# CIN and tower, 512 samples on one core: pairs from four-field blocks, two gather buffers and an unrolled program

## The chip, the cores and the metric

One core of a Trainium2 chip runs the whole program. The metric is the device time of one execution in microseconds (us): the median of three runs before the change is 319.7 us (319.02 to 319.84). Lower is better.

## The reference

For each of 512 samples, 39 fields are looked up in 39 tables (rows of 16 fp32 numbers). Two CIN layers follow: the products of all pairs of rows, element by element over the 16 positions, are summed with weights to 128 channels; the outputs, summed over the 16 positions, and 16 dense numbers go through a tower 272 -> 512 -> 256 -> 1.

```python
e = jnp.stack([tbl_0[ids[:, 0]], ..., tbl_38[ids[:, 38]]], axis=1)      # 512 x 39 x 16
for W in (W0, W1):                                                      # 128 x (39*39), 128 x (128*39)
    inter = (x[:, :, None, :] * x_emb[:, None, :, :]).reshape(B, last * F, D)
    x = jnp.einsum('bid,hi->bhd', inter, W)
    outs.append(x.sum(axis=-1))
h = jnp.concatenate([z, dense_ctx], axis=1)
h = jnp.maximum(h @ W_top1 + b_top1, 0.0)
h = jnp.maximum(h @ W_top2 + b_top2, 0.0)
y = h @ W_top3
```

Since a pair (i, j) and a pair (j, i) give the same product, the first layer needs 780 products and not 1521, with the two weights added.

## The kernel before

The samples are done in four tiles of 128, and each tile in four columns of 32 samples: 32 samples times 16 positions are the 512 columns of a matmul. So there are 16 columns in all.

**Look-up.** GpSimd (POOL) issues an indirect DMA for each field and tile, 156 in all (`look_up`, L309 to 327), in three parts of 13 fields for a tile. There is one buffer `emb`. From the second tile on, each part waits until the part before it in that buffer has been split (`emb_lo_done`), copies its 13 columns of indices to `idx` (L318), waits for that, and issues 13 gathers from `idx`.

**Splitting and turning.** Products are made exact to fp32 by splitting numbers into a high fp32r part (ScalarE, ACT) and the rest (VectorE, DVE). For `emb` these are `emb_split` parts; TensorE (PE) transposes them (`transpose_emb`, L361) when all three parts are there, and ACT moves the result to `embT` (78 rows: high and low of 39 fields).

**First layer.** PE picks fields for 128 rows of pairs with selector matmuls. One selection is the base of each row (`base_rows`, L369), which ACT copies to SBUF (`take_base`); six more are the partners (`partners`, L402), left in PSUM, and one smaller one (L405) holds the 12 pairs over. That is 8 selections for a column block. DVE multiplies the partners, two selections at a time, by the base (`multiply`, L755: one input in PSUM, one in SBUF). ACT rounds the products to `prod_hi` (`products_hi`), DVE subtracts (`products_lo`, both inputs in SBUF), and PE multiplies with the weights in three passes (`main`, L421 to 423, and L425 for the pairs over). `take_x1` moves the 128 x 512 sum to SBUF.

**Second layer.** x1 is transposed (`transpose_x1`), split (`take_x1T`), and multiplied by a block-diagonal arrangement of the embeddings (`gram`, L443 to 445), which 8 small DMAs of SP for each column build in `e_diag`. ACT writes each of the four results of a column to `gram_sb` (`take_gram`). When a tile is whole, `layer2` (L453) sums over 39 fields in 39 fp32 matmuls, in five pieces spread over the next tile.

**Order.** Each engine runs the instructions of `do_tile` in a fixed order, with semaphores between them; tiles 2 to 4 come partly out of a loop (`Fori`) whose body ends with the last tile's tail. In the body the transposes of the next tile's embeddings stand after the first of the four steps of the last column, so what is left of that column, the grams of the last columns and `layer2` come behind them on PE:

```python
if n == -4:
    emb_rows(tile, -1)
    if not last:
        for q in range(4):
            transpose_emb(tile, q)
```

The last tile ends with its grams, `tower1` on the first 384 samples, `layer2` whole, `tower2`, and a short tower in fp32 for the last 128 samples (`h1_late`, `h2_late`).

## Time and profile before

| | |
|---|---|
| median of 3 runs | 319.7 us (319.02 to 319.84) |
| span of the profiled execution | 317.2 us |
| PE busy | 217.7 us (69%) |
| DVE busy | 169.2 us (53%) |
| ACT busy | 157.9 us (50%) |
| POOL busy | 171.7 us (54%), of it 156 gathers 168.7 us |
| chain that ended last | POOL 40%, PE 29%, issue 17%, ACT 7%, DVE 3% |
| PE in 40 slices | 0000000588987069999943999999199999969996 |

The profile gives no time of its own for the profiled execution beyond its span of 317.2 us; the run times lie 2.5 us above it at the median, for what lies around the span. The first seven slices, 55 us, have no PE work, and after 227 us POOL is idle. A busy share is an average over stages, so the row of slices and the chain say more here than the shares do. Matmuls overlap in the pipe, so their mean times exceed the distance from one to the next.

### The profile page before, as it was taken

The page shows a single profiled execution, that of the slowest core. Times are in us where ns is not written, and L with a number is a line of the kernel's source. Part 1 is how long each engine was busy: PE and PEld are TensorE (multiplying, and loading weights), DVE is VectorE, ACT ScalarE, POOL GpSimd, SP SyncE. Part 2 cuts the span into 40 slices and gives each one's busy share as a digit, 9 for nine tenths or more (in the row PEclk, how much of TensorE's full clock was granted, in tenths as well). Part 3 has the DMA queues.
Part 4 walks back from the last instruction along what each step waited for, and adds up shares of the span by engine and source line. Part 5 has one row for each costly group of instructions (what it writes and reads, how often), then busy time and mean ns, then how long its engine had stood idle before and what let it go on. Part 6 is the DMA issues. An engine that isn't in the chain of part 4 may idle for free.

```text
span 317.2 us, 3944 instructions
## 1 busy us (share of the span) xinstructions
PE 217.7 (69%) x1224; PEld 185.0 (58%) x1224; DVE 169.2 (53%) x198; ACT 157.9 (50%) x245; POOL 171.7 (54%) x169
## 2 busy tenths in 40 slices
PE   0000000588987069999943999999199999969996
PEld 0000000455666057889842878998187899859994
DVE  7910000088785049986723588757269975854300
ACT  1200000535455078973543889256298934789412
POOL 5877777777877778778777877877400000000000
PEclk9999999999599769999985799999789999999999
DMA  7930000001121111011120101111110001020000
GB/s 216 382 95 6 6 7 6 7 6 11 20 28 21 15 18 15 5 25 14 19 27 9 23 5 16 16 25 13 19 20 0 10 10 20 6 33 5 2 0 0
DMA packets 26232, 9.37 MB, mean 30 GB/s; under 512 B 22174, under 2 KB 25310, under 8 KB 26093
## 3 DMA queue, kind: packets, MB, share of 16 engines
q1 hardware_dynamic: 21229, 7.96, 10.4%
q0 software_dynamic: 4992, 1.29, 5.3%
q8 instruction: 5, 0.08, 0.1%
q14 instruction: 6, 0.05, 0.1%
HBM read 6.67 MB, written 0.00 MB: 21 GB/s over the span
## 4 chain that ended last, share of the span: by engine, by line
POOL 40%; PE 29%; issue 17%; ACT 7%; DVE 3%; DMA 2%; POOLq 1%; ACTq 0%; DVEq 0%
POOL emb L324 39%; PE gz_ps L453 8%; ACT gram_sb L578 4%; PE x_ps L421 3%; PE x_ps L422 2%; PE x_ps L423 2%; PE sel_ps L402 2%; DMA emb<-tbl_dram,idx 1%; PE gz_ps L361 1%; PE gz_ps L443 1%; DVE prod L755 1%; PE gz_ps L445 1%; PE gz_ps L444 1%; DVE prod_lo L737 1%; ACT embT L578 1%
## 5 line engine op out<-in xcount | busy, mean ns | idle before, releaser
L324 POOL DMA_INDIRECT emb<-tbl_dram,idx x117 | 128.2, 1096 | 40.2 <-issue 32.6
L737 DVE TENSOR_TENSOR prod_lo<-prod,prod_hi 128x1024 fp32r<-128x1024 f32 x48 | 58.6, 1221 | 26.4 <-ACT prod_hi L578 24.2
L361 PE MATMUL gz_ps<-ident_sb,emb_split 128*78 128x128 f32 x48 | 11.6, 411 | 86.7 <-DVE emb_split L737 86.7
L578 ACT ACTIVATE prod_hi<-prod 128x1024 fp32r<-128x1024 f32 x64 | 60.5, 946 | 17.4 <-DVE prod L755 16.6
L755 DVE TENSOR_TENSOR prod<-sel_ps,base_sb 128x1024 f32<-128x1024 f32 x48 | 58.4, 1219 | 15.5 <-PE sel_ps L402 14.5
L361 PEld LDWEIGHTS gz_ps<-ident_sb,emb_split 128*78 128x78 f32 x48 | 8.2, 180 | 88.2 <-issue 87.1
L324 POOL DMA_INDIRECT emb<-tbl_dram,ids_sb x39 | 40.5, 1038 | 14.3 <-issue 11.6
L421 PE MATMUL x_ps<-prod_hi,w_hi 128*128 128x512 f32 x96 | 41.1, 428 | 4.6 <-DVE prod_lo L737 2.6
L578 ACT ACTIVATE gram_sb<-gz_ps 128x320 f32<-128x320 f32 x64 | 42.6, 774 | 2.6 <-PE gz_ps L445 2.6
L737 DVE TENSOR_TENSOR emb_split<-emb,emb_split 128x208 f32<-128x208 f32 x12 | 4.2, 374 | 71.9 <-ACT emb_split L578 71.9
L422 PE MATMUL x_ps<-prod_lo,w_hi 128*128 128x512 f32 x96 | 39.5, 411 | 0.0
L423 PE MATMUL x_ps<-prod_hi,w_lo 128*128 128x512 f32 x96 | 39.2, 408 | 0.0
L578 ACT ACTIVATE emb_split<-emb 128x208 fp32r<-128x208 f32 x12 | 4.2, 380 | 69.4 <-DMA emb<-tbl_dram,ids_sb 41.8
L453 PEld LDWEIGHTS gz_ps<-gram_sb,w_sb 128*128 128x128 f32 x312 | 37.1, 192 | 2.7 <-ACT gram_sb L578 1.7
L453 PE MATMUL gz_ps<-gram_sb,w_sb 128*128 128x128 f32 x312 | 37.7, 276 | 0.5 <-ACT gram_sb L578 0.3
L402 PE MATMUL sel_ps<-embT,sel_r 78*128 78x512 f32 x96 | 34.7, 446 | 0.7 <-DVE prod L755 0.5
L421 PEld LDWEIGHTS x_ps<-prod_hi,w_hi 128*128 128x128 f32 x96 | 19.1, 199 | 11.8 <-ACT x_sb L578 4.9
L423 PEld LDWEIGHTS x_ps<-prod_hi,w_lo 128*128 128x128 f32 x96 | 19.1, 199 | 4.6
L422 PEld LDWEIGHTS x_ps<-prod_lo,w_hi 128*128 128x128 f32 x96 | 19.4, 202 | 3.7
L443 PE MATMUL gz_ps<-e_diag,x1T_hi 128*128 128x320 f32 x64 | 20.2, 316 | 1.4 <-DVE x1T_lo L737 1.4
L444 PE MATMUL gz_ps<-e_diag,x1T_hi 128*128 128x320 f32 x64 | 19.8, 309 | 0.0
L445 PE MATMUL gz_ps<-e_diag,x1T_lo 128*128 128x320 f32 x64 | 19.8, 309 | 0.0
(89 smaller groups left out, 288.0 us busy)
## 6 DMA issues: line engine op xcount, KB each, us to landing
w_sb<-w_dram SPq DMA_DIRECT2D x1, 2496.0 KB
e_diag<-e_rows SPq DMA_DIRECT2D x128, 19.5 KB, 2.0
emb<-tbl_dram,idx POOLq DMA_INDIRECT x117
wt_sb<-wt_dram SPq DMA_DIRECT2D x2, 512.0 KB, 12.6
emb<-tbl_dram,ids_sb POOLq DMA_INDIRECT x39
prod<-w0a_dram SPq DMA_DIRECT2D x1, 448.0 KB
prod<-w0b_dram SPq DMA_DIRECT2D x1, 448.0 KB
prod<-sel_dram SPq DMA_DIRECT2D x1, 312.0 KB
```

Source lines behind the costliest of these rows:

```text
L324: pool.indirect_dma_start(emb[:, f * D:(f + 1) * D], None, tables[f], bass.IndirectOffsetOnAxis(ap=rows_of[:, f:f + 1], axis=0),).then_inc ...
L361: mm = nc.tensor.transpose(emb_ps(q)[0:SPLIT, k * P:(k + 1) * P], emb_split[:, :, 4 * q + k], ident_sb[:, :])
L402: mm = nc.tensor.matmul(sel_ps[s % 2][:, a, :], selector(1 + 2 * s + a), column(c), start=True, stop=True)
L421: nc.tensor.matmul(x1_ps[:, :], w0_hi[:, k, :], hi, start=(k == 0), stop=False)
L422: nc.tensor.matmul(x1_ps[:, :], w0_hi[:, k, :], lo, start=False, stop=False)
L423: mm = nc.tensor.matmul(x1_ps[:, :], w0_lo[:, k, :], hi, start=False, stop=False)
L443: nc.tensor.matmul(o, x1T_hi[:, c % COLS, g, :], e_hi, start=True, stop=False)
L444: nc.tensor.matmul(o, x1T_hi[:, c % COLS, g, :], e_lo, start=False, stop=False)
L453: mm = nc.tensor.matmul(z_ps[:, 0:P], w1_sb[:, j, :], gram_sb[:, j, :], start=(j == 0), stop=(j == F - 1))
L578: return nc.scalar.activation(o, i, ACT.Copy)
L737: return nc.vector.tensor_tensor(o, whole, hi, ALU.subtract)
L755: nc.vector.tensor_tensor(prod[:, s, :, :], sel_ps[s % 2][:, :, :], base, ALU.mult).then_inc(mult_done, 1)
```

## The change

It rewrites the program without loops, all 16 columns written out in order on each engine.

- **Look-up.** `emb` has two buffers. POOL gathers straight from `ids_sb`, without a copy of indices. A tile's parts wait for the same part of the tile before to have landed, and from the third tile on for the split of two tiles earlier.
- **First layer.** The 128 rows hold blocks of four fields, whose six pairs give the 768 products (`blocks_of_fields`; rows that would repeat a pair have weight 0). So a column block has 5 selections: 4 fields and the 34 pairs over (`select`, `select_left`). ACT copies three of the four fields to SBUF (`take_fields`, 1024 and 512 columns). DVE forms the six products in three instructions (`products`): 1024 and 512 columns from `xs` alone, and 1536 from the fourth field in PSUM and `xs`. The high and low parts are made for 1536 columns at a time. The pairs over take 102 rows.
- **Second layer.** The grams of a column come one column later, two results to an ACT instruction of 640 elements (`take_gram`), with one `x1T` buffer. `gram_sb` has two buffers, and `layer2` runs in bursts of 13 matmuls at the columns in `BURST_OF`, summed by DVE (`take_z`).
- **Turning.** The transposes of the next tile stand in the third column of each tile, behind the selections and the products of the fourth. Half of them is evacuated by DVE.
- **End.** `tower1(0)`, `tower1(1)`, the grams of the last column, `tower1(2)`, `tower1(3)`, `layer2`, `tower2(1)`, the late tower, `tower2(0)`.

The core of the diff:

```diff
-        emb = sb("emb", [P, F * D])
+        emb = sb("emb", [P, 2, F * D])
+        xs = sb("xs", [P, 2, SEG, 512])
+        prod = sb("prod", [P, 2, SEG, 512])
+        left = sb("left", [LEFT_ROWS, 512])
...
-            def look_up(tile):
-
+            for t in range(TILES):
                 for p in range(PARTS):
-                    if tile is None:
-                        rows_of = ids_sb
-                    else:
-                        rows_of = idx
-
-                        pool.wait_ge(emb_lo_done, tile * PARTS + (p + 1))
-                        nc.gpsimd.tensor_copy(idx[:, p * PF:(p + 1) * PF],
-                                              ids_sb[:, bass.ds((tile + 1) * F + p * PF, PF)]).then_inc(idx_ready, 1)
-
-                        pool.wait_ge(idx_ready, tile * PARTS + (p + 1))
-                        pool.sem_inc(look_up_begun, 1)
+                    if t >= 1:
+                        pool.wait_ge(looked_up[p], 16 * PF * t)
+                    if t >= 2:
+                        pool.wait_ge(emb_lo_done, PARTS * (t - 2) + p + 1)
                     for f in range(p * PF, (p + 1) * PF):
                         pool.indirect_dma_start(
-                            emb[:, f * D:(f + 1) * D], None, tables[f],
-                            bass.IndirectOffsetOnAxis(ap=rows_of[:, f:f + 1], axis=0),
+                            emb[:, t % 2, f * D:(f + 1) * D], None, tables[f],
+                            bass.IndirectOffsetOnAxis(ap=ids_sb[:, t * F + f:t * F + f + 1], axis=0),
                         ).then_inc(looked_up[p], 16)
-
-            look_up(None)
-            with pool.Fori(0, TILES - 1) as u:
-                look_up(u)
...
+            def select(c, i):
+
+                if c % COLS == 0:
+                    pe.wait_ge(embT_done, 2 * (c // COLS + 1))
+                elif i == 0:
+                    pe.wait_ge(left_mult_done, c)
+                else:
+                    pe.wait_ge(mult_done[1], c)
+                if i == 0 and c - 2 in BURST_OF:
+                    pe.wait_ge(z_taken, takes(*BURST_OF[c - 2]))
+                for a in range(2):
+                    k = 2 * i + a
+                    mm = nc.tensor.matmul(sel_ps[i][:, a, :], sel_r[:, k * P:(k + 1) * P],
+                                          samples(c % COLS * CB, CB), start=True, stop=True)
+                mm.then_inc(sel_done[i], 1)
...
-            def do_tile(tile):
...
+            for s in range(N):
+                more = s + 1 < N
+                turning = s % COLS == COLS - 1
+                if turning:
+                    main(s, 0)
+                if more:
+                    select(s + 1, 0)
+                    select(s + 1, 1)
+                if not turning:
+                    main(s, 0)
+                if s > 0:
+                    gram(s - 1, 0)
+                main(s, 1)
+                if more:
+                    select_left(s + 1)
+                main_left(s)
+                if s > 0:
+                    gram(s - 1, 1)
+                if more:
+                    emb_rows(s + 1)
+                if s % COLS == COLS - 2 and s + 2 < N:
+                    turn_emb(s // COLS + 1)
+                if s in BURST_OF:
+                    t, b = BURST_OF[s]
+                    if b == 0:
+                        pe.wait_ge(w1_in, 16)
+                        pe.wait_ge(g_taken, 2 * COLS * (t + 1))
+                    if b > 0:
+                        pe.wait_ge(z_taken, takes(t, b - 1))
+                    layer2(t, z_ps, b * BF, (b + 1) * BF)
+                turn_x1(s)
+            last = TILES - 1
...
+            for m in range(2):
+                tower1(m)
+            gram(N - 1, 0)
+            gram(N - 1, 1)
+            for m in range(2, 4):
+                tower1(m)
+            pe.wait_ge(g_taken, 2 * N)
+            layer2(last, z_last_ps, 0, F)
+            pe.wait_ge(z_taken, Z_TAKES * last + 2)
+            tower2(1)
...
+            def take_fields(c):
+                act.wait_ge(sel_done[0], c + 1)
+                if c >= 2:
+                    act.wait_ge(left_mult_done, c - 1)
+                copy(xs[:, c % 2, 0:2, :], sel_ps[0][:, :, :]).then_inc(xs_done[0], 1)
+                act.wait_ge(sel_done[1], c + 1)
+                copy(xs[:, c % 2, 2, :], sel_ps[1][:, 0, :]).then_inc(xs_done[1], 1)
+
+            def products_hi(c, i):
+                act.wait_ge(mult_done[i], c + 1)
+                if (n := freed(c, i)) is not None:
+                    act.wait_ge(main_done, n)
+                copy(prod_hi[:, ring(c, i), :, :], prod[:, i, :, :]).then_inc(hi_done, 1)
...
+            for s in range(N):
+                more = s + 1 < N
+                if s > 0:
+                    take_x1T(s - 1)
+                if more:
+                    take_fields(s + 1)
+                    products_hi(s + 1, 0)
+                if s > 0:
+                    take_gram(s - 1, 0)
+                if more:
+                    products_hi(s + 1, 1)
+                take_x1(s)
+                if more:
+                    left_products_hi(s + 1)
+                if s > 0:
+                    take_gram(s - 1, 1)
+                if more:
+                    take_emb_rows(s + 1)
+                if s % COLS == COLS - 2 and s + 2 < N:
+                    split_emb(s // COLS + 1)
+                    take_embT(s // COLS + 1)
+                if s == N - 1:
+                    weights_high(0)
+                    weights_high(1)
+                    z_high()
...
+            def products(c):
+                x = xs[:, c % 2, :, :]
+                dve.wait_ge(xs_done[1], c + 1)
+                if c > 0:
+                    dve.wait_ge(lo_done, step(c - 1, STEP_B))
+                multiply(prod[:, 0, 0:2, :], x[:, 1:3, :], spread(x[:, 0, :], 2))
+                multiply(prod[:, 0, 2, :], x[:, 2, :], x[:, 1, :]).then_inc(mult_done[0], 1)
+                multiply(prod[:, 1, :, :], spread(sel_ps[1][:, 1, :], SEG), x).then_inc(mult_done[1], 1)
+
+            def left_products(c):
+                dve.wait_ge(left_sel_done, c + 1)
+                if c > 0:
+                    dve.wait_ge(lo_done, step(c - 1, STEP_LEFT))
+                multiply(left[:, :], left_ps, xs[0:LEFT_ROWS, c % 2, 0, :]).then_inc(left_mult_done, 1)
+
+            def products_lo(c, i):
+                dve.wait_ge(hi_done, step(c, STEP_A + i))
+                subtract(prod_lo[:, ring(c, i), :, :], prod[:, i, :, :],
+                         prod_hi[:, ring(c, i), :, :].bitcast(F32)).then_inc(lo_done, 1)
...
+            for s in range(N):
+                more = s + 1 < N
+                if s > 0:
+                    take_x1T(s - 1)
+                if more:
+                    products(s + 1)
+                    products_lo(s + 1, 0)
+                    left_products(s + 1)
+                    products_lo(s + 1, 1)
+                    left_products_lo(s + 1)
+                if s % COLS == COLS - 2 and s + 2 < N:
+                    split_emb(s // COLS + 1)
+                    take_embT(s // COLS + 1)
+                if s in BURST_OF:
+                    take_z(*BURST_OF[s])
+                if s == N - 1:
```

How instructions move is shown at three places.

POOL, the look-up of the second tile and the start of the next, before:

```order
L324 DMA emb<-tbl_dram,ids_sb 128x16 x38
L330 UNCONDITIONAL_BRANCH
L330 ISA
L318 ISA [waits emb_lo_done]
L318 COPY idx<-ids_sb 128x13
L324 DMA emb<-tbl_dram,idx 128x16 [waits idx_ready]
L324 DMA emb<-tbl_dram,idx 128x16 x12
L317 REGISTER_ALU
```

and now:

```order
L291 DMA emb<-tbl_dram,ids_sb 128x16 x38
L291 DMA emb<-tbl_dram,ids_sb 128x16 [waits looked_up0]
L291 DMA emb<-tbl_dram,ids_sb 128x16 x12
L291 DMA emb<-tbl_dram,ids_sb 128x16 [waits looked_up1]
L291 DMA emb<-tbl_dram,ids_sb 128x16 x12
L291 DMA emb<-tbl_dram,ids_sb 128x16 [waits looked_up2]
L291 DMA emb<-tbl_dram,ids_sb 128x16 x12
L291 DMA emb<-tbl_dram,ids_sb 128x16 [waits emb_lo_done,looked_up0]
L291 DMA emb<-tbl_dram,ids_sb 128x16 x12
```

The copies and their waits are gone; the waits now name what landed (`looked_up`) and, from the third tile, a split two tiles back.

DVE, one column in the middle of a tile, before (`prod` is the product, `prod_lo` its rest, `x1T_lo` the rest of the transposed x1):

```order
L748 REGISTER_ALU
L750 REGISTER_ALU [waits sel_done]
L755 TENSOR_TENSOR prod<-sel_ps,base_sb 128x1024 [waits hi_done,t_free]
L737 TENSOR_TENSOR prod_hi<-prod,prod_hi 32x512 [waits main_done,hi_done]
L748 REGISTER_ALU
L755 TENSOR_TENSOR prod<-sel_ps,base_sb 128x1024 [waits hi_done,sel_done]
L737 TENSOR_TENSOR prod_lo<-prod,prod_hi 128x1024 [waits main_done,hi_done]
L748 REGISTER_ALU
L755 TENSOR_TENSOR prod<-sel_ps,base_sb 128x1024 [waits hi_done,sel_done]
L737 TENSOR_TENSOR prod_lo<-prod,prod_hi 128x1024 [waits main_done,hi_done]
L748 REGISTER_ALU
L758 TENSOR_TENSOR prod<-sel_ps,base_sb 96x512 [waits hi_done,sel_done]
```

and now, a column with a burst:

```order
L640 TENSOR_TENSOR x1T_lo<-t_ps,x1T_hi 128x512 [waits xT_hi_done]
L643 TENSOR_TENSOR prod<-xs 128x1024 [waits lo_done,xs1_done]
L643 TENSOR_TENSOR prod<-xs 128x512
L643 TENSOR_TENSOR prod<-sel_ps,xs 128x1536
L640 TENSOR_TENSOR prod_lo<-prod,prod_hi 128x1536 [waits hi_done]
L643 TENSOR_TENSOR left<-sel_ps,xs 102x512 [waits lo_done,left_sel_done]
L640 TENSOR_TENSOR prod_lo<-prod,prod_hi 128x1536 [waits hi_done]
L640 TENSOR_TENSOR left_hi<-left,left_hi 34x512 [waits hi_done]
L707 TENSOR_TENSOR z2T<-sel_ps,z2T 128x128 [waits z_done,z_taken]
```

Four multiplications and four subtractions of 1024 or 512 columns became four and three of up to 1536. Two of the multiplications now read `xs` alone.

ACT, one column, before:

```order
L578 ACTIVATE x1T_hi<-t_ps 128x512 [waits t_full]
L616 REGISTER_ALU
L578 ACTIVATE prod_hi<-prod 96x512 [waits main_done,mult_done]
L578 ACTIVATE gram_sb<-gz_ps 128x8x40 [waits g_done] x2
L616 REGISTER_ALU
L578 ACTIVATE prod_hi<-prod 128x1024 [waits main_done,mult_done]
L578 ACTIVATE gram_sb<-gz_ps 128x8x40 [waits g_done] x2
L604 REGISTER_ALU
L578 ACTIVATE e_rows<-t_ps 128x312 [waits diag_in2,t_full]
L578 ACTIVATE x_sb<-x_ps 128x512 [waits main_done]
L616 REGISTER_ALU
L578 ACTIVATE prod_hi<-prod 128x1024 [waits main_done,mult_done]
```

and now:

```order
L491 ACTIVATE x1T_hi<-t_ps 128x512 [waits g_done,xT_full]
L491 ACTIVATE xs<-sel_ps 128x1024 [waits left_mult_done,sel0_done]
L491 ACTIVATE xs<-sel_ps 128x512 [waits sel1_done]
L491 ACTIVATE prod_hi<-prod 128x1536 [waits main_done,mult0_done]
L491 ACTIVATE gram_sb<-gram_ps 128x16x40 [waits g_done]
L491 ACTIVATE prod_hi<-prod 128x1536 [waits main_done,mult1_done]
L491 ACTIVATE x_sb<-x_ps 128x512 [waits xT_full,main_done]
L491 ACTIVATE left_hi<-left 102x512 [waits main_done,left_mult_done]
L491 ACTIVATE gram_sb<-gram_ps 128x16x40 [waits g_done]
L491 ACTIVATE e_rows<-t_ps 128x312 [waits diag_in1,rows_full]
```

The copy of the base selection became two copies to `xs`, and two pairs of gram evacuations became two larger ones. `e_rows` moved behind the second gram, just ahead of the transposed x1 of the same step.

## Rows read from the trace of the kernel before

**Rows 1.** Busy time by stretch: from to, length, engines' busy (instructions), granted clock, DMA share, GB/s.
```profile
57.50:113.70 56.20, 38.46 (x147) 28.12 (x147) 30.79 (x33) 25.07 (x37) 42.73 (x43) 0.87 0.14 15
113.70:172.10 58.40, 47.92 (x283) 41.49 (x283) 37.37 (x42) 35.98 (x56) 44.97 (x43) 0.91 0.15 17
...
228.90:317.20 88.30, 82.32 (x513) 72.74 (x513) 48.24 (x55) 56.37 (x92) 0.00 (x0) 0.98 0.06 10
```

**Rows 2.** Who waited for whom: us in total, times, longest us.
```profile
PE gz_ps L361 <- DVE emb_split L737: 86.7, 4, 57.5
...
POOL emb L324 <- POOL idx L318: 7.3, 9, 0.8
```

**Rows 3.** Groups by form: gathers of tiles 2 to 4, ACT's embT: busy us, mean ns, idle.
```profile
L324 POOL DMA_INDIRECT emb<-tbl_dram,idx x117 | 128.2, 1096 | 40.2 <-issue 32.6 <-POOL idx L318 7.3 <-DVE emb_split L737 0.3
...
L578 ACT ACTIVATE embT<-gz_ps 78x512 fp32r<-78x512 f32 x12 | 11.9, 1059 | 2.8 <-PE gz_ps L361 2.8
```

**Rows 4.** Timeline, where two tiles begin: start us, us, engine, line, what.
```profile
57.54 1.90 PE L361 MATMUL gz_ps<-ident_sb,emb_split 128*78 128x128 f32 x8 [57.54 <-DVE emb_split L737]
...
225.55 0.94 POOL L324 DMA_INDIRECT emb<-tbl_dram,idx  x1 [0.30 <-issue]
...
227.94 0.38 ACT L578 ACTIVATE emb_split<-emb 128x208 fp32r<-128x208 f32 x1 [6.56 <-DMA emb<-tbl_dram,idx]
...
228.86 1.93 PE L361 MATMUL gz_ps<-ident_sb,emb_split 128*78 128x128 f32 x8 [7.07 <-DVE emb_split L737]
```

**Rows 5.** Timeline of POOL and of DVE, 128 to 132 us.
```profile
128.84 1.80 POOL L324 DMA_INDIRECT emb<-tbl_dram,idx  x1 [0.30 <-issue]
130.95 0.94 POOL L324 DMA_INDIRECT emb<-tbl_dram,idx  x1 [0.30 <-issue]
...
128.60 1.23 DVE L737 TENSOR_TENSOR prod_lo<-prod,prod_hi 128x1024 fp32r<-128x1024 f32 x1 [0.28 <-ACT prod_hi L578]
130.27 0.69 DVE L737 TENSOR_TENSOR x1T_lo<-t_ps,x1T_hi 128x512 fp32r<-128x512 f32 x1 [0.44 <-ACT x1T_hi L578]
130.88 1.21 DVE L755 TENSOR_TENSOR prod<-sel_ps,base_sb 128x1024 f32<-128x1024 f32 x1
```

**Rows 6.** Timeline of ACT, 243 to 252 us, in the last tile.
```profile
243.58 1.33 ACT L578 ACTIVATE gram_sb<-gz_ps 128x320 f32<-128x320 f32 x2
244.70 0.64 ACT L578 ACTIVATE x1T_hi<-t_ps 128x512 fp32r<-128x512 f32 x1
...
249.64 0.47 ACT L578 ACTIVATE e_rows<-t_ps 128x312 f32<-128x312 f32 x1
250.01 0.59 ACT L578 ACTIVATE x_sb<-x_ps 128x512 f32<-128x512 f32 x1
250.48 1.06 ACT L578 ACTIVATE prod_hi<-prod 128x1024 fp32r<-128x1024 f32 x1
251.43 1.33 ACT L578 ACTIVATE gram_sb<-gz_ps 128x320 f32<-128x320 f32 x2
```

**Rows 7.** Timeline of PE: transposes of x1, main, gram and the last layer2.
```profile
127.70 0.63 PE L385 MATMUL t_ps<-ident_sb,x_sb 128*128 128x128 f32 x4
...
129.79 0.39 PE L423 MATMUL x_ps<-prod_hi,w_lo 128*128 128x512 f32 x1
130.01 0.31 PE L443 MATMUL gz_ps<-e_diag,x1T_hi 128*128 128x320 f32 x1
130.16 0.31 PE L444 MATMUL gz_ps<-e_diag,x1T_hi 128*128 128x320 f32 x1
...
295.23 8.87 PE L453 MATMUL gz_ps<-gram_sb,w_sb 128*128 128x128 f32 x78
```

**Rows 8.** Timeline: the first and last column end of a tile on PE, then DVE's last instruction.
```profile
183.27 0.39 PE L425 MATMUL x_ps<-prod_hi,w_hi 96*128 96x512 f32 x1
...
218.61 0.40 PE L425 MATMUL x_ps<-prod_hi,w_hi 96*128 96x512 f32 x1
...
304.14 0.29 DVE L784 COPY z2T<-gz_ps 128x128 f32<-128x128 f32 x1 [5.31 <-PE gz_ps L453]
```

More of the change, by code:

```diff
@@ L114, in count @@
[L114 to L129 removed]
+SLOTS = 4
@@ new lines, in blocks_of_fields, with left_pairs, rows_of_blocks, place @@
+def blocks_of_fields():
+    blocks = [tuple((i + a) % F for a in base) for base in DIFFERENCES for i in range(F)]
+    return blocks + [(j, j + F // 3, j + 2 * F // 3, j) for j in range(TRIPLES)]
+def left_pairs():
+    pairs = [(i, i) for i in range(TRIPLES, F)]
+    for j in range(TRIPLES, F // 3):
+        t = (j, j + F // 3, j + 2 * F // 3)
+        pairs += [(t[0], t[1]), (t[1], t[2]), (t[2], t[0])]
+    return pairs
+def rows_of_blocks():
+    blocks, left = blocks_of_fields(), left_pairs()
+    wanted = {}
+    for rows in (HI_ROWS, LO_ROWS, WLO_ROWS):
+        for (u, _), p in zip(left, rows):
+            wanted[p] = u
+    row_of = {}
+    def place(p, seen):
+        for b, block in enumerate(blocks):
+            if wanted[p] in block and b not in seen:
+                seen.add(b)
+                if b not in row_of or place(row_of[b], seen):
+                    row_of[b] = p
+                    return True
+        return False
+    for p in wanted:
+        assert place(p, set())
+    free = [p for p in range(P) if p not in wanted]
+    out = [None] * P
+    for b, block in enumerate(blocks):
+        if b in row_of:
+            p = row_of[b]
+            first = wanted[p]
+            rest = list(block)
+            rest.remove(first)
+            out[p] = (first, *rest)
+        else:
+            out[free.pop()] = block
+    return out, left
@@ L447, in layer2, with turn_emb @@
-            def layer2(tile, j0, j1):
-                if j0 == 0:
-                    pe.wait_ge(g_taken, count(tile, SLOTS, 0))
+                return embT[0:SPLIT, b0:b0 + n, :].rearrange("p b d -> p (b d)")
+            def turn_emb(t):
+                pe.wait_ge(emb_lo_done, PARTS * (t + 1))
+                for half in range(2):
+                    if t > 0 and half == 0:
+                        pe.wait_ge(left_mult_done, COLS * t)
+                    for q in range(8):
+                        mm = nc.tensor.transpose(
+                            sel_ps[half][0:SPLIT, q // 4, q % 4 * P:(q % 4 + 1) * P],
+                            emb_split[:, :, 8 * half + q], ident_sb[:, :])
+                    mm.then_inc(emb_turned, 1)
@@ L538, in _ @@
-            pe.wait_ge(consts_in, 7 * 16)
-            do_tile(None)
-            pe.wait_ge(w1_in, 16)
-            with pe.Fori(0, TILES - 1) as u:
-                do_tile(u)
-            end = TILES - 1
-            do_tile(end)
-            layer2(end, 0, F)
-            pe.wait_ge(tower_in, 5 * 16)
-            for m in range(M2 // P):
-                tower2(m)
-            pe.wait_ge(z_taken, 2 * TILES + 1)
+            pe.wait_ge(consts_in, 8 * 16)
+            pe.wait_ge(sel_ready, 1)
@@ L884 @@
             w0b[p, c] = w0[:, j * F + i]
+    for p, fields in enumerate(rows):
+        for c, (a, b) in enumerate(PAIRS):
+            i, j = fields[a], fields[b]
+            if frozenset((i, j)) not in seen:
+                seen.add(frozenset((i, j)))
+                weigh(p, c, i, j)
+    for kind in (HI_ROWS, LO_ROWS, WLO_ROWS):
+        for (i, j), p in zip(left, kind):
+            weigh(p, CHUNKS, i, j)
+            seen.add(frozenset((i, j)))
+    assert len(seen) == F * (F + 1) // 2
     dense, wt1 = np.asarray(inputs["dense_ctx"]), np.asarray(inputs["W_top1"])
```

755 lines of the change are left out of this document (297 added, 458 removed).

## The prediction

> **What bounds the kernel now.** I read the busy times by stretch first, to see which engine is full where, then the waits, then the timeline at the places where a tile begins. From 57.5 to 228.9 us PE is busy for 38 to 48 us of each tile's 56 to 58 [rows 1], so it does not set the pace. It sits idle 86.7 us in four waits, for the split of the gathered rows ahead of its transposes [rows 2]. The gathers of POOL run without a pause: the 117 of tiles 2 to 4 take 128.2 us and have 40.2 us between them [rows 3]. The last begins at 225.55 and ends at 226.49, ACT splits at 227.94, and PE turns the last tile at 228.86, 2.4 us behind the last gather's end [rows 4]. So the end is **gathers until 226.5, 2.4 us to PE, and 88.3 us of work on the last tile** [rows 1, 4], 317.2 in all. The stretch behind 228.9 has PE at 82 of 88 us and a granted clock of 0.98 [rows 1].
>
> **What a gather costs.** An undisturbed one takes 0.94 us plus 0.30 before the next, 1.246 with rounding [rows 4, 5]. The group's mean is 1.096 [rows 3], so 117 x (1.096 - 0.945) = 17.7 us are stretches. Where do they come from? The gather of 128.84 takes 1.80 us: DVE's subtraction, both inputs in SBUF, began at 128.60 and ended at 129.83, and the gather ends 0.81 later. The gather of 130.95 has DVE at work too, but on a multiplication with one input in PSUM, begun at 130.88, and takes 0.94 [rows 5]. I read this as: a gather that begins while DVE works on two SBUF inputs waits for that work's end. Index copies add 9 waits of 0.8 against 0.30, plus the copies: 7.3 us [rows 2]. Check: 117 x 1.246 + 17.7 + 7.3 = 170.8, and from 55.6 to 226.5 there are 170.9.
>
> **Part by part.** (1) *No index copies, second buffer.* The 7.3 us go. The second buffer gives nothing of its own: gathers already follow each other, as their waits are 0.3 us once [rows 3]. The new waits name parts that landed a tile ago, so they cost nothing.
>
> (2) *A column's chain.* Per column, selections fall from 8 to 5, but PE has room, so that is worth nothing until the tail. The cycle runs through ACT and DVE. DVE: 512 columns take 0.69, 1024 take 1.22 [rows 5], so 1536 some 1.75, with 0.08 of overlap. ACT: from one to the next, x1 0.47, 1024 columns 0.95, e_rows 0.37, a pair of grams 1.12 [rows 6]; so 1536 some 1.42, and a gram of 640 elements 1.12. Counted from the first multiplication of a column: the first three products are there at 1.83; ACT then does high 1.42, gram 1.12, high 1.42, x1 0.47, pairs over 0.48, gram 1.12, e_rows 0.47 to its end: 8.3. PE turns x1 in 0.63 [rows 7]: 9.0. ACT takes it, 0.54, then copies the fields, 0.95 and 0.60: 11.1. With some 0.2 for handoffs 11.3 us a column, and 11.6 with a burst, where 26 passes at 0.11 (8.87/78) [rows 7] and DVE's sum push PE's turn back a little. DVE's own work, 9 us, and PE's (18 mains at 0.22, 12 grams at 0.15 [rows 7], 5 selections, a burst: 11 at most) lie beside it. Before, the ends of columns lie (218.61 - 183.27)/3 = 11.8 apart [rows 8], so a column alone gains little.
>
> (3) *Do the columns or the gathers set a tile?* From PE's turn to the first products I count 8.6 us (8 transposes 1.93 [rows 4], ACT's evacuation of 1024, 1.9 if 512 take 1.06 [rows 3], the second half beside it, main of the column before, two selections, the field copies 1.6). Three columns and the 9.9 until the next split can stand: 8.6 + 34.2 + 9.9 = 52.7 us.
>
> (4) *The gathers under the new DVE work.* Stretches of two SBUF inputs without a gap are now: the first two multiplications 1.83 (`xs` with `xs`), the first subtraction 1.75, and the second with that of the pairs over 2.36. The multiplication from PSUM stays outside. A gather that begins at a random moment waits on average the sum of half the squares over the column: (1.67 + 1.53 + 2.78)/11.3 = 0.53 us. Before it is 3 x 0.74 + 0.24 = 2.47 us2, or 0.21 over 11.8 us; with 28 of 39 gathers meeting column work (some 41 us at 1.46 each) that makes 5.9 a tile, and 17.7/3 = 5.9 are measured. Now column work lasts 3 x 11.3 + 8.3 = 42 us a tile, 42/(1.246 + 0.53) = 24 gathers meet it, 12.6 us. The beat of gathers and columns may lock: 7 gathers to a column give 9.6 us, 6 give 14.3. Below lies 0 (no such stretches), above 20. I take 12.5, nearest the check against the measured 5.9. A tile's gathers are then 48.6 + 12.5 = 61.1 us, above the 52.7 of (3), so **gathers still bound**. The last one ends at 226.5 - 7.3 - 17.7 + 37.5 = 239.0, and PE turns at 241.4.
>
> The Trainium skill, SBUF — State Buffer, section Who interferes with whom, says that a DVE instruction with two SBUF inputs contends with a GpSimd instruction that reads SBUF, but also infers that a `tensor_tensor` does not stall descriptor generation, which needs the write interface. By the second sentence (4) would be 0; the 1.80 of the gather at 128.84 speaks against it.
>
> (5) *The last tile.* 8.6 us to the products of column 13, three columns of 11.6 to those of column 16, then 31 us to `layer2`: 9.4 to the turn of column 15's x1, gram, second half of main, gram and the last burst to 18.7, then z copied, split by ACT and, behind two weight subtractions of 1.2 each, by DVE to 22.5, two `tower1` 2.5, two grams with ACT between 3.5, two `tower1` 2.5. Before, `tower1` lay between grams; here the last burst and z stand ahead of it. `layer2` begins 74.4 us behind the turn, against 66.4 before (295.23 - 228.86) [rows 4, 7]. From there to the end 22.0 us [rows 1, 7], of it 13 behind the copy of z at 304.14 [rows 8], kept: the `tower2` order hides some 0.4 of a wait and adds one for z of 0.3. So the tail is 96.4, against 88.3. Its bounds are 91 (chain 10.6, z hidden) and 103 (chain 12.6 and more).
>
> **Sum.** 317.2 - 7.3 + (37.5 - 17.7) + (96.4 - 88.3) = 337.8 us of span. The median lies 2.5 us above the span shown, so 340.3; I say **340 us**. Start-up keeps its 57.5 us [rows 4]: 39 gathers without column work. Two memsets fewer and one small DMA more lie beside them.
>
> **Rivals.** *Gathers go unstretched* (faster). The two subtractions and the two new multiplications would not hold a gather, or the beat falls into the gaps each time. Then the columns bound with 52.7: 57.5 + 3 x 52.7 + 96.4 = 312.0, median 314.5. It decides if the stretch is under 4 us a tile. For it: 0.94 beside the PSUM multiplication [rows 5]. Against it: 1.80 beside the subtraction, and a mean of 1.096 [rows 3, 5]. *Stretch as before.* The larger pieces of DVE work are fewer, and the gathers lose the old 5.9: 340.3 - 19.8 = 320.5. *The chain is longer*: handoffs of 0.2 more at each of six places make 12.6 a column, and a gather beat of 1.9 us: (14.3 to 18 a tile) 347 to 356. *The tail does not grow*: the last tile in 89 us, 333; that lies in my range. The change does what it says in the instruction order, so I give nothing to it not doing so.
>
> **How the numbers follow.** Forecast (329 to 350): 0.62. Unstretched: 0.15. As before: 0.10, of it 0.03 faster and 0.05 the same. Longer chain: 0.13. A measurement here tells about 0.3%, 1 us, from no change. Faster 0.18, same 0.05, slower 0.77. The range 316 to 352 leaves out the unstretched case and the worst of the long chain, 0.2.
>
> **What would show it.** The gathers of tiles 2 to 4 at a mean of 1.2 to 1.35 us instead of 1.096, long ones beside `prod<-xs` and `prod_lo`, none beside `prod<-sel_ps,xs`; no wait for an index copy; the last transposes at about 241 us; columns 11 to 12 us apart; `layer2` at 74 us behind the transposes. I am wrong if the gathers' mean stays near 1.1, if PE waits for DVE's or ACT's column work rather than the split at a tile's start, or if the columns come at 10 us.

## The result, and the profile after

The changed kernel takes **342.8 us** (median of 4 runs, 341.9 to 343.6) against 319.8 us before (319.0 to 321.0, 4 runs): ratio 1.0717, 95% interval 1.0677 to 1.0756. The forecast was 340. The profiled execution spans 341.5 us with a mean granted clock of 0.905.

Busy time by stretch, from PE's turn of one tile to the next, after (columns as in [rows 1]):

```profile
55.60:119.20 63.60, 33.83 (x142) 26.84 (x142) 36.93 (x34) 30.86 (x37) 51.72 (x40) 0.84 0.13 16
119.20:181.40 62.20, 41.93 (x218) 35.29 (x218) 38.90 (x38) 36.77 (x44) 50.32 (x40) 0.83 0.14 16
181.40:242.90 61.50, 47.24 (x270) 40.30 (x270) 39.52 (x40) 36.88 (x44) 47.99 (x38) 0.89 0.14 16
242.90:341.50 98.60, 87.81 (x547) 78.17 (x547) 46.22 (x51) 53.16 (x69) 0.00 (x0) 0.95 0.04 7
```

A tile takes 61.5 to 63.6 us, where it took 56 to 58 [rows 1], and the last one 98.6 instead of 88.3. PE is busy for 34 to 47 us of a tile, DVE for 37 to 40, ACT for 31 to 37. None of them is full. Only POOL is: of its 63.6, 62.2 and 61.5 us, what is not busy is the 0.30 us between two gathers.

The gathers of tiles 2 to 4 as one group (busy us, mean ns, idle before), then the chain that ended last by line (cut), both after:

```profile
L291 POOL DMA_INDIRECT emb<-tbl_dram,ids_sb x117 | 151.7, 1297 | 35.6 <-issue 35.3 <-DVE emb_split L640 0.3
```

```profile
POOL 43%; PE 25%; issue 14%; DVE 9%; ACT 6%; DMA 2%; POOLq 0%; ACTq 0%; DVEq 0%
```

The mean gather went from 1096 ns [rows 3] to 1297. Over 117 gathers and against 945 ns undisturbed that is 41.2 us of stretch, where [rows 3] held 17.7. The new group has no idle time "<-POOL idx": the copies' 7.3 us [rows 2] are gone, and nothing stands in their place. The waits, after (us in total, times, longest us):

```profile
PE sel_ps L307 <- DVE emb_split L640: 99.3, 4, 55.6
ACT emb_split L491 <- DMA emb<-tbl_dram,ids_sb: 76.0, 6, 16.4
...
ACT prod_hi L491 <- DVE prod L643: 29.7, 17, 2.8
```

PE still waits in the same four places for the same split [rows 2], now for 99.3 us instead of 86.7. The split waits for gathered rows. DVE's and ACT's waits for products and for their inputs are long in sum too, but none is over 3.1 us, and none of them ends last at a tile's start. The granted clock fell in the first two of these stretches as well (0.84 and 0.83, for 0.87 and 0.91 in [rows 1]), but PE spends them waiting for the split, so this doesn't set the time.

Where the 24.3 us of span came from, by these readings: copies -7.3, gathers' stretch +23.5, a first tile that is 1.9 us quicker (PE's first turn at 55.65, [rows 4] had 57.54), last tile +10.3. That sums to 24.6. The first tile's part lies in its own gathers: their mean is 977 ns for 1038 before, where one gather during start-up took 4.34 us.

The timeline where a gather meets DVE, after, POOL's rows and then DVE's (start us, us, engine, line, what, idle before):

```profile
142.61 2.39 POOL L291 DMA_INDIRECT emb<-tbl_dram,ids_sb  x1 [0.30 <-issue]
145.30 2.21 POOL L291 DMA_INDIRECT emb<-tbl_dram,ids_sb  x1 [0.30 <-issue]
...
150.31 1.90 POOL L291 DMA_INDIRECT emb<-tbl_dram,ids_sb  x1 [0.30 <-issue]
152.52 0.94 POOL L291 DMA_INDIRECT emb<-tbl_dram,ids_sb  x1 [0.30 <-issue]
...
142.43 1.75 DVE L640 TENSOR_TENSOR prod_lo<-prod,prod_hi 128x1536 fp32r<-128x1536 f32 x1
144.10 0.69 DVE L643 TENSOR_TENSOR left<-sel_ps,xs 102x512 f32<-102x512 f32 x1
144.94 1.76 DVE L640 TENSOR_TENSOR prod_lo<-prod,prod_hi 128x1536 fp32r<-128x1536 f32 x1 [0.15 <-ACT prod_hi L491]
...
150.17 1.83 DVE L643 TENSOR_TENSOR prod<-xs 128x1024 f32<-128x1024 f32 x2 [0.71 <-ACT xs L491]
151.91 1.75 DVE L643 TENSOR_TENSOR prod<-sel_ps,xs 128x1536 f32<-128x1536 f32 x1
```

The gather of 142.61 begins inside the subtraction of 142.43 and ends at 145.00, 0.82 us behind that subtraction's end (144.18). The next begins at 145.30, inside the next subtraction (end 146.70), and ends at 147.51, again 0.81 behind. The gather of 152.52 lies inside the multiplication from PSUM (151.91 to 153.66) and takes 0.94: not held. The gather of 150.31 is the one that does not fit what I wrote. It begins inside a row of two multiplications that ends at 152.00, and ends at 152.21. Had it waited for both, it would have ended at 152.81. It waited for the first alone: 1.22 us of DVE, to 151.39, and 0.82 more.

### The profile page after: what moved, and what is told of

It reads as the page before. It is cut to its first block, busy times and chain, and to the rows that moved or that the text cites. A ratio compares the mean times of both kernels' runs of the same rounds, so it can differ in the third digit from the quotient of the medians.

```text
span 341.5 us, 3299 instructions
## 1 busy us (share of the span) xinstructions
PE 210.8 (62%) x1176; PEld 180.6 (53%) x1176; DVE 172.3 (50%) x184; ACT 162.2 (47%) x201; POOL 190.0 (56%) x160
## 4 chain that ended last, share of the span: by engine, by line
POOL 43%; PE 25%; issue 14%; DVE 9%; ACT 6%; DMA 2%; POOLq 0%; ACTq 0%; DVEq 0%
POOL emb L291 43%; PE sel_ps L384 4%; DVE prod L643 4%; DVE prod_lo L640 3%; PE x_ps L384 3%; ACT gram_sb L491 2%; PE sel_ps L307 2%; PE sel_ps L324 2%; ACT xs L491 2%; PE x_ps L349 2%; PE x_ps L350 2%; PE x_ps L351 2%; DMA emb<-tbl_dram,ids_sb 1%; PE gram_ps L377 1%; PE t_ps L363 1%
## 5 line engine op out<-in xcount | busy, mean ns | idle before, releaser
L291 POOL DMA_INDIRECT emb<-tbl_dram,ids_sb x156 | 189.8, 1217 | 50.4 <-issue 46.9
L307 PE MATMUL sel_ps<-ident_sb,emb_split 128*78 128x128 f32 x64 | 14.3, 414 | 99.3 <-DVE emb_split L640 99.3
L491 ACT ACTIVATE prod_hi<-prod 128x1536 fp32r<-128x1536 f32 x32 | 47.6, 1487 | 31.6 <-DVE prod L643 29.7
L640 DVE TENSOR_TENSOR prod_lo<-prod,prod_hi 128x1536 fp32r<-128x1536 f32 x32 | 56.0, 1753 | 1.4 <-ACT prod_hi L491 0.2
L491 ACT ACTIVATE gram_sb<-gram_ps 128x640 f32<-128x640 f32 x32 | 41.4, 1295 | 3.9 <-PE gram_ps L379 3.9
L643 DVE TENSOR_TENSOR prod<-xs 128x1024 f32<-128x1024 f32 (+1 forms) x32 | 29.2, 955 | 21.4 <-ACT xs L491 21.4
L491 ACT ACTIVATE xs<-sel_ps 128x1024 f32<-128x1024 f32 (+1 forms) x32 | 24.2, 809 | 11.6 <-PE sel_ps L324 11.2
L643 DVE TENSOR_TENSOR prod<-sel_ps,xs 128x1536 f32<-128x1536 f32 x16 | 28.0, 1751 | 0.0
L384 PE MATMUL sel_ps<-gram_sb,w_sb 128*128 128x128 f32 x234 | 27.9, 276 | 0.0
L377 PE MATMUL gram_ps<-e_diag,x1T_hi 128*128 128x320 f32 x64 | 21.1, 330 | 10.7 <-ACT gram_sb L491 10.7
L384 PEld LDWEIGHTS sel_ps<-gram_sb,w_sb 128*128 128x128 f32 x234 | 26.9, 192 | 0.0
```

The source lines that it names most:

```text
L291: pool.indirect_dma_start(emb[:, t % 2, f * D:(f + 1) * D], None, tables[f], bass.IndirectOffsetOnAxis(ap=ids_sb[:, t * F + f:t * F + f + ...
L307: mm = nc.tensor.transpose(sel_ps[half][0:SPLIT, q // 4, q % 4 * P:(q % 4 + 1) * P], emb_split[:, :, 8 * half + q], ident_sb[:, :])
L377: nc.tensor.matmul(o, x1T_hi[:, g, :], e_hi, start=True, stop=False)
L384: mm = nc.tensor.matmul(o, w1_sb[:, j, :], gram_sb[:, t % 2, j, :], start=(j == j0), stop=(j == j1 - 1))
L491: return nc.scalar.activation(o, i, ACT.Copy)
L640: return nc.vector.tensor_tensor(o, whole, hi, ALU.subtract)
```

## The experiments

Eight kernels were run, each beside the kernel before on the same chip; the ratios are to that kernel.

### e1: the index copies out, the rest as before

```diff
-            with sp.Fori(0, TILES - 1) as u:
+            for u in map(np.int64, range(TILES - 1)):
...
-                        nc.gpsimd.tensor_copy(idx[:, p * PF:(p + 1) * PF],
-                                              ids_sb[:, bass.ds((tile + 1) * F + p * PF, PF)]).then_inc(idx_ready, 1)
...
+                    if t >= 2:
+                        pool.wait_ge(emb_lo_done, PARTS * (t - 2) + p + 1)
...
+                            emb[:, t % 2, f * D:(f + 1) * D], None, tables[f],
+                            bass.IndirectOffsetOnAxis(ap=ids_sb[:, t * F + f:t * F + f + 1], axis=0),
```

> The kernel before with the change's look-up alone: two emb buffers, gathers straight from ids_sb, no index copies, written out without loops; columns, products and tail as before. Theory (gathers set the pace, and the copies cost them 7.3 us): the last gather ends about 7 us earlier (219), the mean of a gather stays near 1.10 us, median 311 to 314. Rival (unrolling or the second buffer itself costs something): 319 or more.

Measured: 309.7 us (308.5 to 310.6), ratio 0.9699, 0.9616 to 0.9782. The span is 308.7. The gathers of tiles 2 to 4 and one of tile 1, and the last of all:

```profile
L320 POOL DMA_INDIRECT emb<-tbl_dram,ids_sb x118 | 127.7, 1082 | 36.0 <-issue 36.0
```

```profile
216.74 0.94 POOL L320 DMA_INDIRECT emb<-tbl_dram,ids_sb  x1 [0.30 <-issue]
```

The stretch stays (127.7 - 118 x 0.945 = 16.2 us), the idle time falls from 40.2 [rows 3] to 36.0, and the last gather ends at 217.7 instead of 226.5. That is 8.8 us: 1.5 are less stretch, and 7.3 are left for the copies. The first tile is no quicker (PE's first turn is at 57.59), and the last tile takes 0.4 us more, so the span is 8.5 us shorter. The medians differ by 9.6 to 10 us; the rest lies within the scatter of the runs. **This one part of the change, taken alone, beats both kernels.** Everything else in the change costs some 33 us on top of it.

### e2: the first two multiplications with one input in PSUM

The products have the same sizes and places in the order. They are of other fields than the reference's.

```diff
-                multiply(prod[:, 0, 0:2, :], x[:, 1:3, :], spread(x[:, 0, :], 2))
-                multiply(prod[:, 0, 2, :], x[:, 2, :], x[:, 1, :]).then_inc(mult_done[0], 1)
+                multiply(prod[:, 0, 0:2, :], spread(sel_ps[1][:, 1, :], 2), x[:, 1:3, :])
+                multiply(prod[:, 0, 2, :], sel_ps[1][:, 1, :], x[:, 1, :]).then_inc(mult_done[0], 1)
```

> The changed kernel, but the first two multiplications take the fourth field in PSUM as one input instead of two inputs in SBUF, so that products of the wrong fields are formed; sizes, waits and order are unchanged. Theory (a gather that begins while DVE works on two SBUF inputs waits for its end): the stretch falls from 13.8 to about 9.5 us a tile (half squares 4.3 instead of 6.0 over a column), no gather is long beside these two, the last gather ends 9 to 14 us earlier, median 329 to 334. Rival (gathers wait for any DVE work, or for something else): the gathers' mean stays at 1.21 and the median at 342 to 343.

Measured: 329.7 us (327.6 to 330.1), ratio 1.0317, 1.0227 to 1.0407, as the theory said. The gathers, of e2:

```profile
L291 POOL DMA_INDIRECT emb<-tbl_dram,ids_sb x117 | 137.9, 1178 | 35.7 <-issue 35.7
```

137.9 - 110.6 = 27.3 us of stretch instead of 41.2. Two DVE instructions a column, of the same length and at the same place, cost 13 us of the whole kernel by where one input lies. The agreement in size with the 9.5 us a tile expected is in part luck: three gathers (66.88, 87.22 and 141.68) are held by a subtraction that begins after them, and they make up 7.0 of the 27.3 us.

### e3: the third multiplication with both inputs in SBUF as well

Again with other fields' products.

```diff
-                multiply(prod[:, 1, :, :], spread(sel_ps[1][:, 1, :], SEG), x).then_inc(mult_done[1], 1)
+                multiply(prod[:, 1, :, :], spread(x[:, 0, :], SEG), x).then_inc(mult_done[1], 1)
```

> The changed kernel, but the third multiplication takes both inputs from xs (its products are then wrong ones); sizes, waits and order are unchanged. Theory: the three multiplications and the first subtraction become one stretch of some 5.1 us that holds a gather, half squares 15.8 over a column, some 22 us of stretch a tile instead of 13.8: median 360 to 372, single gathers of up to 6 us. Rival (the input's place does not matter): 342 to 343.

Measured: 342.7 us (341.1 to 344.5), ratio 1.073, 1.0635 to 1.0825. **A miss**: no slower than the changed kernel. POOL and DVE in e3:

```profile
140.57 1.48 POOL L291 DMA_INDIRECT emb<-tbl_dram,ids_sb  x1 [0.30 <-issue]
142.35 1.97 POOL L291 DMA_INDIRECT emb<-tbl_dram,ids_sb  x1 [0.30 <-issue]
144.62 1.36 POOL L291 DMA_INDIRECT emb<-tbl_dram,ids_sb  x1 [0.30 <-issue]
146.29 2.63 POOL L291 DMA_INDIRECT emb<-tbl_dram,ids_sb  x1 [0.30 <-issue]
...
140.00 3.50 DVE L643 TENSOR_TENSOR prod<-xs 128x1024 f32<-128x1024 f32 x3 [1.07 <-ACT xs L491]
143.42 1.75 DVE L640 TENSOR_TENSOR prod_lo<-prod,prod_hi 128x1536 fp32r<-128x1536 f32 x1
...
146.35 1.75 DVE L640 TENSOR_TENSOR prod_lo<-prod,prod_hi 128x1536 fp32r<-128x1536 f32 x1
```

DVE works on two SBUF inputs without a gap from 140.00 to 145.17. A gather that had to wait out the whole stretch would begin at 140.57 and end near 146. It ends at 142.05, 0.83 us behind the first of the three multiplications (1.22 long). The next begins at 142.35 and ends at 144.32, 0.82 behind the third (143.50). The one after it ends at 145.98, 0.81 behind the subtraction. So the wait here is for **one instruction, the one under way**, and a gather gets in between two that follow each other at once. Over the traces of before, after, e1, e2 and e3, 189 of the 192 gathers that begin inside a two-SBUF instruction fit this to 0.06 us; of the 45 where another such instruction follows at once, 43 do.

More gathers are held (15 or 16 a tile against 12), each for less, and the sum of 40.5 us is that of the changed kernel. This rule alone does not make the sums equal. Averaged over every moment at which the gathers of tiles 2 to 4 could begin, and taken 117 times, it gives 26.6 us for the changed kernel and 36.5 for e3; from the moments at which the gathers do begin, it gives 35.7 and 36.4. In the changed kernel they begin at worse moments than chance would have it, and in e3 they don't. So that e3 costs nothing extra is in part luck of the beat.

### e4: what the columns take with no gathers beside them

Only the first tile's rows are gathered; the later tiles read them again, so all four tiles compute the first tile's samples.

```diff
-            for t in range(TILES):
+            for t in range(1):
...
-                    act.wait_ge(looked_up[p], 16 * PF * (t + 1))
+                    act.wait_ge(looked_up[p], 16 * PF)
...
-                         emb[:, t % 2, p * PF * D:(p + 1) * PF * D].rearrange("p (f d) -> p f d", d=D),
+                         emb[:, 0, p * PF * D:(p + 1) * PF * D].rearrange("p (f d) -> p f d", d=D),
```

> The changed kernel without the gathers of tiles 2 to 4: their split reads the rows of tile 1 again, so three quarters of the look-up are left out. It shows the pace of the columns alone. Theory: 9.2 us from PE's turn to the first products, three columns of 11.6 to 11.8 and 9.9 us, 54 to 55 us a tile instead of 62.4: median 317 to 322, so the new columns alone are no faster than the kernel before. Rival (the columns are quick and only the gathers are slow): under 305.

Measured: 310.3 us (308.1 to 311.5), ratio 0.973, 0.9632 to 0.9828: 7 us under the lower end that I gave. PE turns tiles at 54.95, 101.33, 153.86 and 208.27, so a tile takes 46.4, 52.5 and 54.4 us, 51.1 on average, and the last one 98.9. I had taken 54 to 55 for all three; the first has no second layer beside it and is 6 us quicker. What it settles: the columns could do with 310, and the remaining 32.6 us of the changed kernel are the gathers'. By the interval of the ratio, that is 1.7 to 3.7% under the kernel before, so even the columns alone gain little.

### e5 and e6: no two-SBUF products, by writing in place

In e5 and e6, the product goes back into the PSUM tile of its selection, so the subtraction too has one input in PSUM. e5 is the kernel before with that edit; e6 has that of e1 as well.

```diff
-                    pe.wait_ge(mult_done, count(tile, SLOTS, n - 1))
+                    pe.wait_ge(lo_done, count(tile, SLOTS, n - 1))
...
-                    nc.vector.tensor_tensor(prod[:, s, :, :], sel_ps[s % 2][:, :, :], base,
+                    nc.vector.tensor_tensor(sel_ps[s % 2][:, :, :], sel_ps[s % 2][:, :, :], base,
...
-                    subtract(prod_lo[:, s, :, :], prod[:, s, :, :],
+                    subtract(prod_lo[:, s, :, :], sel_ps[s % 2][:, :, :],
```

> The kernel before with its products written back over the selections in PSUM, so that no multiplication or subtraction of the first layer has two inputs in SBUF; a selection buffer is then free only when the subtraction is done. Index copies and the single emb buffer stay. Theory: a gather then waits for none of this work; the 17.8 us of stretches fall to under 1, the gathers' mean to 0.95 us, the last gather ends near 209 instead of 226.5. The columns may become a little slower, as DVE waits for selections (0.7 us a step at most). Median 300 to 306. Rival (the gathers are long because DVE or the semaphores are busy, wherever the data lie): the mean stays at 1.09 and the median at 317 or more.

> The products in PSUM and the change's look-up (two buffers, no copies) together in the kernel before. Theory: the last gather ends near 201, PE turns the last tile at 204 if the columns keep up (50 to 52 us a tile would make it 208 to 213), and 88 to 92 us of tail follow: median 294 to 304. Rival (the columns become the bound at 12.5 us and more): 305 to 312.

Measured: 390.9 us (390.3 to 392.9), ratio 1.2295, and 393.0 (391.4 to 393.5), ratio 1.2344. **The gathers became as short as expected, the time did not.** The gathers of e5:

```profile
L324 POOL DMA_INDIRECT emb<-tbl_dram,idx x117 | 110.9, 948 | 40.2 <-issue 32.9 <-POOL idx L318 7.3
```

The mean falls from 1096 [rows 3] to 948 ns: no stretch is left (0.3 us of 17.7), with the same gathers and DVE instructions of the same number. That is the plainest evidence that the stretch comes from the second SBUF input. In e6 the last gather ends at 200.1, 26 us ahead of the kernel before. In e5 it ends at 245.9 and not near 209, since the one `emb` buffer makes two index copies wait for a split, up to 22.9 us. The time went into another wait. The waits of e6:

```profile
DVE prod_lo L729 <- ACT prod_hi L570: 72.5, 26, 7.8
ACT base_sb L570 <- PE t_ps L361: 59.6, 16, 7.6
...
PEld sel_ps L397 <- DVE prod_lo L729: 48.1, 16, 4.6
```

A selection's PSUM tile is now held until the subtraction has read it, and PE's selections wait for that with all of PE's other work queued behind them. DVE waits for ACT, ACT for PE and PE for DVE. A tile takes 70.2, 75.9 and 73.6 us from turn to turn, so the columns bound and the free gathers are worth nothing.

### e7: the changed kernel with its last grams ahead of the tower

```diff
-            for m in range(2):
-                tower1(m)
             gram(N - 1, 0)
             gram(N - 1, 1)
-            for m in range(2, 4):
+            for m in range(4):
                 tower1(m)
...
+            z_low()
+            weights_low(1)
```

> The changed kernel with another order at its end alone: the last column's transposed x1 and grams ahead of the tower's first layer, the first weight subtraction ahead of the copy of z, and the second behind the split of z. Theory (the tail grew since z and two weight subtractions stand ahead of the tower, and the grams behind half of it): layer2 starts 3 to 6 us earlier after PE's turn than the 76.8 us of the changed kernel, median 337 to 340. Rival (the tail is long by its columns alone): 342 to 343.

Measured: 341.1 us (340.0 to 341.7), ratio 1.0716, 1.0657 to 1.0776. By its ratio it can't be told from the changed kernel (1.0717). In the trace the effect is there. PE's turn of the last tile and the start of `layer2`, of e7:

```profile
241.78 2.57 PE L307 MATMUL sel_ps<-ident_sb,emb_split 128*78 128x128 f32 x11 [9.67 <-DVE emb_split L636]
...
316.22 1.95 PE L384 MATMUL x_ps<-gram_sb,w_sb 128*128 128x128 f32 x16
```

That is 74.4 us from one to the other, against 76.8 in the changed kernel. The expected 3 to 6 us were 2.4: the direction was right and the size about half.

### e8: e6 with PE's selections issued last in a step

```diff
-                    if (n + 3 < 0 or not last) and n != -3:
-                        partners(tile, n + 3)
...
+                    if (n + 3 < 0 or not last) and n not in (-4, -3):
+                        partners(tile, n + 3)
```

> Kernel: the products written in place into the PSUM tiles of the selections together with the unrolled gathers (as in e6), and PE now issues the selections of column n+3 behind the main products, the gram turns and the second layer's matmuls of step n, where e6 issued them ahead. Theory (PE's own order made e6's columns some 20 us long, because the main products stood behind selections that waited for a PSUM buffer): the columns fall to 12 to 14 us, so that the gathers bound the tiles again, and the median is 296 to 312 us. Rival (two PSUM buffers, each held from the selection to the last product that reads it, are too few whatever PE's order): columns stay at 16 us or more and the median stays over 340 us. Gathers remain unstretched in both, their mean under 970 ns.

Measured: 332.3 us (329.4 to 334.7), ratio 1.0372, 1.028 to 1.0463: **between the two expectations**. The gathers stay at 944 ns. Tiles now take 54.7, 60.6 and 59.0 us, so the order of PE's work made some 15 us a tile of e6's length. But the cycle through the two PSUM tiles is still there. The waits of e8:

```profile
PEld sel_ps L394 <- DVE prod_lo L731: 41.3, 23, 3.8
ACT prod_hi L572 <- DVE sel_ps L749: 32.3, 16, 3.6
```

PE's selections still wait 23 times for the subtraction, and a tile at 59 to 60 us is longer than 39 undisturbed gathers (48.6). Both theories held a part: the order cost more, and with two PSUM tiles and this order e8 is still slower than e1. No run had more tiles. e8's order has a price of its own at the end: its last tile takes 99.4 us, where that of the kernel before takes 88.4.

## Why the prediction was right

*Step (1), copies and buffer.* Right. The copies' wait is absent, and the second buffer added none. In e1's trace the copies alone are worth the 7.3 us predicted, beside 1.5 us less stretch.

*Steps (2) and (3), columns.* Right in size. The last products of the columns in the last tile, after (PE):

```profile
267.83 0.39 PE L356 MATMUL x_ps<-left_hi,w_hi 102*128 102x512 f32 x1
279.63 0.39 PE L356 MATMUL x_ps<-left_hi,w_hi 102*128 102x512 f32 x1
291.37 0.39 PE L356 MATMUL x_ps<-left_hi,w_hi 102*128 102x512 f32 x1
```

They are 11.8 us apart, predicted 11.6; the durations worked out for 1536 columns (1.75 on DVE, 1.42 on ACT) came as 1.75 and 1.49. That gathers bound and not columns is shown by e4: 51 us a tile for the columns, 61.5 to 63.6 measured with gathers.

*Step (4), the gathers.* The term that decides the sign, 12.5 us a tile, measured 13.7 (41.2/3), but **one step of its working was wrong**. I took instructions that follow each other at once as one stretch to be waited out (1.83, 1.75, 2.36) and squared the whole. e3 shows, and the gather of 150.31 above, that each instruction counts alone. Counted so, a gather at a random moment would wait (0.74 + 0.24 + 1.53 + 1.53 + 0.24)/11.8 = 0.36 us a column's time, by the same working 9 to 10 us a tile and not 12.5. The average over every moment of this look-up, taken from the trace, is 8.9 a tile. What made up for it is, first, what I had set aside as a chance, the beat. A gather that is let go ends 0.81 us behind DVE's instruction, and the next begins 0.30 later, 1.11 us behind it, where the following subtraction is under way: 142.61 and 145.30 above are such a pair. Twelve of 39 gathers of a tile are held, for 1.1 us each. From the moments at which the gathers begin, the rule gives 11.9 us a tile, so where they begin is worth 3.0. What sets those moments is argued from such rows, not tested by a run with shifted gathers. The second part, 1.8 us a tile, is two gathers held by a subtraction that begins after them (last section); nothing in the prediction has it. So the result was right in part by luck: one error made the term too large, two things left out would have made it larger, and they nearly cancelled.

The rule that I refined from the runs (a gather that begins inside a two-SBUF instruction ends 0.81 us behind the end of that one instruction) gives, from the starts and ends in the traces, 17.3 us for the kernel before (17.7 measured), 17.2 for e1 (16.2), 35.7 for the change (41.2), 20.3 for e2 (27.3) and 36.4 for e3 (40.5).

The Trainium skill, SBUF — State Buffer, section Who interferes with whom, says that a DVE instruction with two SBUF inputs contends with a GpSimd instruction that reads SBUF, and one with at most one SBUF input, outside the modes that use two ports, doesn't. e2 and e5 agree, with means of 1178 and 948 ns for 1297 and 1096. Its inference that `tensor_tensor` does not stall descriptor generation cannot be carried over to these gathers: 12 a tile were stalled by just that instruction. They also read their indices from SBUF, which may be why; no run here issued a DMA from GpSimd without indices, so that is not shown.

*Step (5), the last tile.* Forecast 96.4, measured 98.6. By its terms: first products 9.2 us behind the turn (252.11 - 242.94) for 8.6; three columns 35.3 (287.41 - 252.11) for 34.8; from there to `layer2` 32.3 for 31; the end 21.8 for 22.0. The third is the one most off. Against the kernel before, whose last tile took 88.4, the last column's products come 3.8 us later behind the turn (301.69 - 242.94, for 283.85 - 228.86), and the way from there to `layer2` is 6.6 us longer (18.0 for 11.4). Where the third term went, after, DVE's rows and then PE's:

```profile
305.97 0.29 DVE L707 TENSOR_TENSOR z2T<-sel_ps,z2T 128x128 f32<-128x128 f32 x1 [7.79 <-PE sel_ps L384]
306.18 2.35 DVE L640 TENSOR_TENSOR prod_lo<-wt_sb,prod_hi 128x1024 fp32r<-128x1024 f32 x2
...
305.70 0.60 PE L363 MATMUL t_ps<-ident_sb,x_sb 128*128 128x128 f32 x4
309.73 0.49 PE L394 MATMUL sel_ps<-dense_r,wt1d_r 96*128 96x384 f32 x1 [3.43 <-DVE embT L640]
310.01 0.52 PE L396 MATMUL sel_ps<-embT,prod_hi 128*128 128x384 f32 x1
310.33 0.52 PE L397 MATMUL sel_ps<-embT,prod_hi 128*128 128x384 f32 x1
...
319.73 8.87 PE L384 MATMUL x_ps<-gram_sb,w_sb 128*128 128x128 f32 x78
```

PE has nothing for 3.43 us, since `tower1` waits for the split of z behind two weight subtractions, as predicted. What I did not have is that the matmuls behind that gap start 0.32 us apart, where the last ones before `layer2` are 0.18 apart. Busy time by stretch shows why, after:

```profile
309.70:312.50 2.80, 2.77 (x9) 2.80 (x10) 0.37 (x1) 0.27 (x1) 0.00 (x0) 0.54 0.00 0
...
316.00:319.70 3.70, 3.45 (x20) 3.46 (x21) 0.00 (x0) 2.46 (x4) 0.00 (x0) 1.00 0.00 0
```

Behind the idle 3.43 us the granted clock is 0.54, close to the lower level (1.2 GHz, 0.5), and later 1.00. In e7, with the grams ahead of `tower1`, PE is never idle there for more than 1.5 us, the clock from 311 us on is 1.00, and 2.4 us came back.

*The rivals.* "Gathers go unstretched" needs a stretch under 4 us a tile, and 13.7 came. "Stretch as before" fell to the same number. "The chain is longer" came true in neither part: 11.8 us a column, not 12.6, and a stretch under its 14.3. "The tail does not grow" did not come either: it grew by 10.3 us.

*Start-up.* I kept 57.5 us and it was 55.65, which pulled the sum back by 1.9. The 39 gathers of the first tile are not all undisturbed, as I had them: start-up work holds some.

*The sum.* The span came at 341.5 for 337.8: 3.7 more stretch, 2.2 more tail, 1.9 less start-up. The median is nearer, 342.8 for 340.3, by the 2.5 us that I put between span and time. Those 2.5 compare the median of three runs with the span of one; in each run since, the time lies 1.8 to 2.0 us above that run's own span.

## What to carry to other kernels

An engine that is nowhere near busy can be the one that sets the time, by holding up the engine that is the bound. When gathers on GpSimd are the bound, ask of each DVE instruction beside them whether both inputs are in SBUF, and let one stay in PSUM, provided that this does not hold the PSUM tile longer: e5 won back all of the 17.7 us of stretch and was still 72 us slower than before, by the tile that was held. And split a large rewrite first: the part that takes work off the bounding engine (e1) was worth 3% alone, and the parts that sped up engines with time to spare cost over 10% on top of it.

## What the runs showed of the hardware that was not expected

- The wait ends 0.81 to 0.83 us behind the end of a single DVE instruction, also when the next two-SBUF instruction follows at once (150.31 in the changed kernel; 140.57, 142.35 and 144.62 in e3). Three gathers of the five traces don't fit. Two begin 0.002 and 0.035 us behind the start of the DVE instruction and take 0.95 and 0.94, as if they came first (96.35 in e1, 64.13 in e3); these two DVE instructions take 0.03 and 0.06 us longer than the others of their form. The third, at 68.77 in e3, waits for the subtraction under way and for the next one too, and takes 3.63.
- Some gathers are held by a subtraction that begins after them. In e3 the gather of 146.29 takes 2.63 us with DVE's subtraction beginning at 146.35. In the changed kernel one at 99.25 takes 2.58 (DVE at 99.27), and one at 67.69 takes 4.65 us, beside two subtractions in a row from 68.10 to 71.52:

```profile
67.69 4.65 POOL L291 DMA_INDIRECT emb<-tbl_dram,ids_sb  x1 [0.30 <-issue]
...
68.10 3.42 DVE L640 TENSOR_TENSOR prod_lo<-prod,prod_hi 128x1536 fp32r<-128x1536 f32 x2
```

  Other gathers with DVE beginning as closely behind them take 0.94, among them all such of the kernel before. Such cases are nearly all of what the rule leaves unexplained, 5.5 us in the changed kernel and 7.0 in e2, and why they and not the others are held stays open.
- At equal DVE work the place of the inputs alone moved the time of the whole kernel by 4% (e2 against the change).
